# State-space and expert stages: order of transposes, stores and splits changed, constant products added

**Profiler page.** The page is one execution under the profiler, slowest core; times in us unless marked ns, Lnnn a source line. Parts: engine busy times, 40 slices in busy tenths (PEclk is TensorE's granted clock), DMA queues, the critical chain, the costliest instruction groups (busy, mean ns, idle before and its releaser), DMA issues. The chain is left out here.

```text
span 3062.1 us, 33207 instructions
## 1 busy us (share of the span) xinstructions
PE 2443.4 (80%) x9976; PEld 1161.8 (38%) x9976; DVE 1902.4 (62%) x3089; ACT 1252.1 (41%) x2028; POOL 1384.4 (45%) x795
## 2 busy tenths in 40 slices
PE   5899999996489999955777778787786546999993
PEld 3334444433245555532222223232222123555552
DVE  3888888885432232223888889888888954322224
ACT  1455555553322222224656555564555422222220
POOL 2112222212235555404657575665767632555551
PEclk7899999998689999967889989898998776999997
DMA  3533333230641111123123130413213037111115
GB/s 85 67 47 49 49 51 52 42 43 8 244 148 45 42 45 44 40 90 96 39 82 80 48 100 28 114 27 101 73 35 87 31 99 268 48 44 44 46 44 180
DMA packets 139890, 222.39 MB, mean 73 GB/s; under 512 B 19940, under 2 KB 102756, under 8 KB 135620
## 3 DMA queue, kind: packets, MB, share of 16 engines
q1 hardware_dynamic: 119816, 178.58, 23.1%
q0 software_dynamic: 13632, 37.24, 3.9%
q10 hardware_dynamic: 6272, 4.46, 0.5%
HBM read 117.20 MB, written 44.04 MB: 53 GB/s over the span
## 5 line engine op out<-in xcount | busy, mean ns | idle before, releaser
L1195 DVE TENSOR_TENSOR_SCAN mamba_state<-mamba_decay,mamba_drive 128x512 f32<-128x512 f32 x512 | 598.5, 1209 | 182.9 <-POOL mamba_drive L1034 69.7
L1034 POOL TENSOR_TENSOR mamba_drive<-mamba_dtx,mamba_b_bc 128x2048 f32<-128x2048 f32 x128 | 579.3, 4530 | 251.6 <-DVE mamba_state L1195 230.1
L1864 PE MATMUL moe_h<-moe_w_all,moe_xs_t 128*128 x1136 | 538.6, 597 | 12.2 <-SPq L1770 12.2
L1120 ACT ACTIVATE mamba_decay<-mamba_dt,mamba_a_neg 128x512 f32<-128x512 f32 x512 | 350.2, 689 | 350.1 <-DVE mamba_state L1195 349.6
L528 DVE TENSOR_REDUCE att_negmax<-att_ring 128x1 f32<-128x512 f32 x512 | 340.7, 687 | 94.2 <-PE att_ring L673 86.2
L470 ACT ACTIVATE att_probs<-att_st 128x512 f32<-128x512 f32 x512 | 291.6, 599 | 256.6 <-PE att_ob L710 113.8
L1285 PE MATMUL mamba_ya<-mamba_state,mamba_fold 128*64 128x512 f32 x1024 | 288.7, 691 | 117.0 <-DVE mamba_state L1203 116.9
L1794 POOL TENSOR_TENSOR moe_hid<-moe_up,moe_sil 128x512 f32<-128x512 f32 x142 | 179.1, 1261 | 343.2 <-issue 315.4
L1203 DVE TENSOR_TENSOR mamba_state<-mamba_state,mamba_cb 128x1024 f32<-128x1024 f32 x256 | 306.1, 1196 | 3.3 <-PE mamba_cb L1277 3.2
L1881 PE MATMUL moe_opx<-moe_w_all,moe_hid_t 128*128 x1136 | 282.2, 391 | 2.2 <-ACT moe_hid_t L1814 2.2
L1881 PEld LDWEIGHTS moe_opx<-moe_w_all,moe_hid_t 128*128 128x128 f32 x1136 | 204.3, 189 | 135.1 <-issue 113.1
(11 more groups left out here) (251 smaller groups left out, 3296.3 us busy)
## 6 DMA issues: line engine op xcount, KB each, us to landing
moe_w_all<-in_w_all SPq DMA_DIRECT2D x16, 1536.0 KB, 16.2
mamba_dt<-mamba_padded SPq DMA_DIRECT2D x32, 512.0 KB, 7.9
mamba_dtx<-mamba_expert_rows SPq DMA_DIRECT2D x32, 512.0 KB, 8.6
mamba_b_bc<-b_rows SPq DMA_DIRECT2D x128, 128.0 KB, 2.9
att_q<-att_part SPq DMA_DIRECT2D x96, 128.0 KB, 4.8
att_k<-att_part SPq DMA_DIRECT2D x96, 128.0 KB, 5.1
moe_b_all<-in_b_all SPq DMA_DIRECT2D x16, 640.0 KB, 17.2
moe_x_rows<-x_rows SPq DMA_DIRECT2D x8, 1024.0 KB, 9.6
```

The lines of the kernel that those rows point to most:

```text
L1034: nc.gpsimd.tensor_tensor(drive[:, m % 2, :, :], source["dtx2"][:, m % 2, :, :], over_blocks(b_bc[:, p % 2, :]), ALU.mult).then_inc(t["dri ...
L1120: nc.scalar.activation(decay[:, k % 2, :], source["dt2"][:, m % 2, i, :], ACT.Exp, scale=a_neg[:, m % 2, i, m // 2 % NP:m // 2 % NP + 1]). ...
L1195: nc.vector.tensor_tensor_scan(state[:, n % NSLOT, i, :], decay[:, i % 2, :], drive[:, n % 2, i, :], 0.0, ALU.mult, ALU.add).then_inc(t["s ...
L1864: last = nc.tensor.matmul(out[:, i % 2, :], xs_t[:, i % 2, c, :], w_all[:, bass.ds(e * WE + at + c * HID, HID)], start=(c == 0), stop=(c = ...
```

**Timings so far.**

| what | value |
|---|---|
| median time (lowest to highest of 3) | 3060.12 us (3059.34 to 3068.09) |
| profiled execution, its time | 3063.89 us |
| span of that execution | 3062.1 us |
| busy: TensorE / VectorE / ScalarE / GpSimd | 2443.4 / 1902.4 / 1252.1 / 1384.4 us |
| VectorE busy from 1460 to 1500 us (sequence in mid course) | 34.88 of 40 us |
| VectorE busy from 1660 to 1700 us (sequence's end) | 30.33 of 40 us |
| VectorE scans waiting for "issue", 1450 to 2380 us | 57.8 us in 19 waits |
| VectorE scans waiting for ScalarE's decay, same stretch | 54.1 us in 34 waits |
| granted TensorE clock, 810 to 820 us | 0.97 |
| granted TensorE clock, each 10 us slice from 820 to 860 us | 0.50 |
| granted TensorE clock, each 10 us slice from 870 to 960 us | 1.00 |

**Reference program.**

```python
# state-space stage, per sequence (d_inner 512, d_state 16)
xn = layernorm(x)
x_b, z = split(xn @ w_in)
x_b = silu(causal_conv4(x_b) + conv_b)
B_mat, C_mat = split(x_b @ w_xproj)
dt = softplus(x_b @ w_dt + b_dt)
h = exp(dt * A) * h + dt * B * x_b          # scan over the 512 tokens
y = (h . C + D * x_b) * silu(z)
out = y @ w_out + residual

# MoE stage, per token: the two best of 8 experts
logits = xt @ gate_w.T + gate_b
top_v, top_i = top_k(logits, 2)
out_e = (h0 * silu(h1)) @ w2.T + b2         # h0, h1 = xt @ w0.T + b0, xt @ w1.T + b1
out = sum(softmax(top_v) * out_e[top_i])
```

**Patch.** In the state-space stage TensorE transposes the rows of the next sequence (T0, T1) before the last sums of the sequence in hand, and ScalarE takes them at pieces 2 and 4; a few other pieces of ScalarE's order move (Ln of the softplus from 44 to 45, the gate's Silu from 47 to 51). GpSimd splits B and C behind drives 15 and 16, not 13 and 14. SyncE stores the finished output before it spreads dt, and stores B before it spreads dt times x. In the MoE stage TensorE gets 28 products with constant operands between the counts and the chunks, and 48 before the first rows; nothing reads their results.

```diff
@@ sync, state-space @@
-                    if prologue:
-                        spread(ph.other["dt2"], dt, "dt_ready", "dt_loaded")
                     if epilogue:
                         row = (ph.batch - 1) * S
                         sp.wait_ge(t["pp_taken"], ph.turn("O1"))
                         sp.dma_start(token_major(x_out_d[row:row + S, :]), out[:, :, :]).then_inc(t["x_stored"], 16)
                     if prologue:
-                        spread(ph.other["dtx2"], soft, "dtx_ready", "dtx_loaded")
+                        spread(ph.other["dt2"], dt, "dt_ready", "dt_loaded")
                         sp.wait_ge(t["pp_taken"], ph.turn("X"))
...
                         sp.dma_start(ph.other["b_d"], xd[0:NS, :]).then_inc(t["b_stored"], 16)
+                        spread(ph.other["dtx2"], soft, "dtx_ready", "dtx_loaded")
                         sp.wait_ge(t["b_stored"], at("b_stored", 16))
@@ gpsimd, state-space @@
-                            if ph.has_unit(14):
-                                pool.wait_ge(t["drive_ready"], ph.unit(14) + 1)
+                            if ph.has_unit(16):
+                                pool.wait_ge(t["drive_ready"], ph.unit(16) + 1)
...
-                        if prologue and m in (13, 14):
-                            split_b_c(m - 13)
+                        if prologue and m in (15, 16):
+                            split_b_c(m - 15)
@@ scalar, state-space @@
-                    takes = {4: "T0", 5: "T1", 7: "I0", 11: "I1", 13: "I2", 15: "C0", 17: "C1", 21: "C2", 22: "I3", 25: "C3",
+                    takes = {2: "T0", 4: "T1", 8: "I0", 11: "I1", 13: "I2", 15: "C0", 17: "C1", 21: "C2", 22: "I3", 24: "C3",
...
-                        if prologue and k == 44:
+                        if prologue and k == 45:
                             ln_soft()
-                        if core and k == 47:
+                        if core and k == 51:
                             gate_activation()
@@ tensor, state-space @@
+                    if prologue:
+                        fill("T0")
+                        fill("T1")
                     if epilogue:
                         add_half(-1, 0, True)
...
                     if prologue:
-                        fill("T0")
-                        fill("T1")
                         fill("I0")
@@ tensor, routing @@
+            for _ in range(28):
+                nc.tensor.matmul(tp[:, 2, :], before[:, :], lanes[:, 0:S // CH, :].rearrange("p a j -> p (a j)"), start=True, stop=True)
             for c in range(CHUNKS):
@@ tensor, experts @@
+            for _ in range(48):
+                nc.tensor.matmul(hp[:, 1, 0:2 * P], ident[:, :].bitcast(BF16)[:, 0:P], ident[:, :].bitcast(BF16), start=True, stop=True)
             transpose_rows(0)
```

**Estimate beforehand.** The prediction took VectorE's scans to set the pace in the state-space stage. It summed 45 us gained there and 12 us in two MoE stages to 57 us less, giving 3003 us, range 2984 to 3024.

**Outcome.** The edit saved 1.1% of the run time.

| | before | after |
|---|---|---|
| median time, same comparison | 3060.2 us (3059.34 to 3068.09) | 3027.34 us (3025.17 to 3031.97) |
| ratio, 95% interval | | 0.9889 [0.9869, 0.9909] |
| span of the profiled execution | 3062.1 us | 3030.2 us |
| state-space stage, first scan of the core to the last gate product on VectorE | 1425.9 to 2479.7 us: 1053.8 us | 1423.0 to 2448.1 us: 1025.1 us |
| one full sequence, first to second gate product | 136.3 us | 130.1 us |

The kernel is 32.9 us faster, and the two profiled executions differ by 31.9 us. Of these, 28.7 us lie between the first scan and the last gate product of the state-space stage. Another 2.9 us lie ahead of it (the first counts of routing, up to which nothing is changed, already come 2.8 us sooner), and 0.3 us behind it. So the MoE stages gave nothing.

A forecast was written before the change was run, and what follows sets the result against it.

The forecast's parts named there:

- the MoE stages' 12 us: Both MoE stages, routing and first expert products: constant products that start the clock were to save 12 us in all.
- Six sequences, about 25 us: State-space stage, sequence heads: T0 and T1 done ahead of the sums remove a 4.34 us scan wait, about 25 us.
- 29 us: State-space stage, near sequence ends: earlier output store and later split remove a 4.97 us scan wait, six times, about 29 us.
- Part comes back: 1.5 us per sequence, 9 us.: State-space stage: dtx transfers land a little later while VectorE runs 5 us earlier, normalisation waits, 9 us lost.
- At full clock VectorE paces the chunks, 5 us less per MoE stage.: Routing: 28 constant products raise TensorE's clock before the 64 chunk products (16.94 us at half clock), saving 5 us per stage.
- The clock may have fallen by then: 1 us: MoE stage: 48 constant products could halve the first expert products' 3.78 us, but SyncE's delay leaves 1 us.
- The sum: Whole kernel: 45 us gained in the state-space stage and 12 us in two MoE stages, 57 us in all.
- The slow case: State-space stage: late dtx stalls drive 16 and normalisation, some 8 us in six sequences, ending at 3090 us; slower 0.03.

**Why the prediction was wrong.**

The forecast was 3003 us, 57 us less than before, with a range of 2984 to 3024; the time came out at 3027.3 us, 32.9 us less. The direction and the source of the gain were right. Two terms of the sum failed: what comes back in the state-space stage was mis-sized (23.5 us for 9), and the MoE stages' 12 us rested on a wrong cause and were nothing.

- **The cause of the gain.** The kernel is faster because VectorE's scans no longer stall in two places per sequence of the state-space stage. A scan at a sequence's head had waited 3.1 to 4.4 us for its decay, since ScalarE stood behind a transpose that TensorE made only after the last sums; a scan near the end had waited 4.7 to 5.6 us for a drive, since GpSimd stood behind the output store. Both stalls are gone from the trace. The stretch from first scan to last gate product took 1053.8 us before and 1025.1 us after; with the transposes moved alone it was 1032.2 us, and with the order of SyncE's stores and the split of B and C moved alone 1033.2 us.
- **"Six sequences, about 25 us" for the heads and "29 us" for the late drives.** Both terms were nearly right as stalls removed. The heads' figure was read from one head of 4.34 us; the six measured 4.1, 4.3, 4.4, 3.1, 3.1 and 3.3 us, 22.4 us in all. The six late drives measured 30.6 us. Together 53.0 us went, for 54 in the forecast.
- **"Part comes back: 1.5 us per sequence, 9 us."** This step failed by size, and in one half of its reason. ScalarE's normalisation of the next rows must wait for the transfers of dt times x, because it overwrites the memory that they read. It waited 3.9 us in one sequence followed in the trace and 24.5 us over six, and the scans behind it stalled 4.1 us there and 26.4 us over six, of which 2.9 us had been there before: 23.5 us came back, not 9. With the normalised rows in other memory the kernel took 2996.4 us for 3027.3, these stalls were gone, and the distance from first to last gate product fell from 882.0 to 856.7 us. The half that missed is that the transfers would land later. Counted from the sequence's first scan they landed 4.2 us sooner (120.6 us behind it for 124.8), but ScalarE was ready to normalise 8.4 us sooner (116.8 us for 125.2). The small slack stood in the trace before: at the second sequence's end the last transfer landed at about 1676.1 us, 8.4 us after its issue at 1667.67, and normalisation began at 1676.38 without a wait, 0.3 us later; in the first sequence, which has no late drive, it had already waited 2.06 us. An estimate from these rows is that of the 5.0 us won at the late drive some 4.7 us would come back as a wait of ScalarE's. With store order and split moved alone it was 2.5 to 3.2 us per sequence, with the whole change 3.6 to 4.9 us.
- **"At full clock VectorE paces the chunks, 5 us less per MoE stage."** This step failed. The chunks are eight groups of eight one-hot products in routing, and 28 constant products were put ahead of them to raise TensorE's clock. The forecast read 16.94 us for the 64 products together with a granted clock of 0.50, and took the one for the cause of the other. The constant products did bring the clock to 1.00 at the first chunk, and from its first product to VectorE's release it still took 2.34 us, for 2.33 at 0.50. With both operands contiguous the eight took 1.14 us at a clock of 0.50; with only the stationary one contiguous, 2.21 us. It is the moving operand, read one bf16 element every 16 bytes, that sets 0.26 us per product. The Trainium skill has a rule for it, on the page "SBUF — State Buffer", section "Door 1: The DMA port swizzle": SBUF has 16-byte lines, and each access that crosses to a new line pays. By that rule every element of this operand pays, and the traces agree.
- **"The clock may have fallen by then: 1 us" for the 48 products.** These were to raise the clock for the first expert products. It had fallen, in the first stage: TensorE idled 4.5 us for SyncE, and the first four expert products took 3.78 us as before. In the second stage the idle time was 2.75 us and they took 3.02 us, for 3.78 before. The Trainium skill says on the page "TensorE: Matmul & The Clock Gate", section "What's actually happening", that the clock is let through at half its pulses by default and in full after activity. The rise behind the 48 products and the fall within the first stage's idle stretch agree with it; in the chunks, though, the granted clock fell from 1.00 to 0.50 while TensorE's records show no idle time. Without any constant products the kernel took 3025.3 us, no slower than with them.
- **The sum.** For the state-space stage 54 us of stalls were to go and 9 us to return, 45 us net. In the profiled executions 53.0 us went and 23.5 us returned. The other waits of scans fell by 5.4 us, and the waits for output products and for the last gate rose by 6.3 us (0.5 to 5.9 us and 4.3 to 5.3 us). That is 28.6 us, and the stage got 28.7 us shorter. The last sequence, from seventh to last gate product, took 109.2 us for 105.4: there VectorE waits 2.39 us for the first output product, for 0.53 before, and 1.51 us for 0.30 behind the gate's Silu, which the change moved. The forecast's 12 us for the MoE stages were nothing. Ahead of the changed stages the profiled execution is 2.8 us shorter, in instructions that the change leaves as they were.
- **The slow case.** The forecast's way to slower, 8 us in each of six sequences beyond all that is won there, would by its own terms be 3060 + 48 - 12 = 3096 us and not 3090. The waits for the transfers did come, and stayed below what was won.

What stays open: how much of the last sequence's 3.8 us, and of the longer waits for the transfers of dt times x against those with the store order and the split alone (24.5 us for 16.5), comes from ScalarE's moved pieces (Ln one piece later, Silu four) was not tried. That one stretch of unchanged instructions ended 1.6 to 9.8 us sooner in the profiled executions of the changed kernels than in that of the kernel before has no explanation here, and so some 3 us of the 32.9 us may not be the change's.

**What to carry to other kernels.**

When two stalls of the pacing engine are removed, look for what does not get faster with it, here a transfer whose source memory is to be overwritten. What is won ahead of it counts only as far as its slack goes, and the rest returns as a wait; memory that is shared to save space is a likely place. A half clock beside slow products is no proof that the clock makes them slow: compare the time per product with its columns, and look at the operands' strides before products are added to raise the clock. And a layout that one engine reads badly may be the one that another writes well, so price the writes before it is turned.

**What the runs showed of the hardware.**

- A product of 128x128 by 128x144 in bf16 took 0.26 us with the moving operand at one element every 16 bytes, at a granted clock of 1.00 as at 0.50 (first chunk to VectorE's release 2.34 and 2.33 us), and about 0.12 us contiguous at 0.50 (eight in 1.14 us, of which 0.33 us are the last one's own). With the moving operand strided, making the stationary one contiguous left 0.25 us per product (eight in 2.21 us); its loads took 0.10 to 0.17 us in all layouts.
- VectorE's comparison with a bf16 output of 128x1024 took 0.68 us contiguous and 4.70 us with elements 256 bytes apart; its bf16 product of 128x576 took 0.45 us contiguous and 2.81 us with elements 288 bytes apart.
- The granted clock fell from 1.00 to 0.50 while these strided products ran and TensorE's records show no idle time, between 831.8 and 833.9 us.
- In the first stage the clock fell within an idle stretch of 4.50 us; in the second it was still 1.00 through an idle stretch of 2.75 us and fell during the products behind it, which then took 3.02 us for 3.78.
